# VectorE finishes the last four expert tiles, constant rows come by a transfer, and the rings of exponentials and of tile buffers grow, with new instruction orders

### Which function is being tuned?

```python
def reference(x, wq, wk_down, wv_down, wk_up, wv_up, wo, router_w, router_b, experts):
    x = x + 0.5 * ffn(layernorm(x), router_w, router_b, experts)
    x = x + attn(layernorm(x), wq, wk_down, wv_down, wk_up, wv_up, wo)
    x = x + 0.5 * ffn(layernorm(x), router_w, router_b, experts)
    return x

def ffn(tokens, router_w, router_b, experts):            # 8 experts of 128 x 128
    probs = softmax(tokens @ router_w.T + router_b)
    top_p, top_i = top_k(probs, 2)
    w = top_p / sum(top_p)
    y_all = einsum('nh,ehd->ned', tokens, experts)
    return sum_k(w_k * y_all[top_i_k])

def attn(x, ...):                                        # 8 heads of 128, 2 key/value heads
    q = x @ wq
    k, v = (x @ wk_down) @ wk_up, (x @ wv_down) @ wv_up   # latent width 32
    scores = where(causal, q @ k.T * 128 ** -0.5, lowest)
    return (softmax(scores) @ v) @ wo
```

### What was edited?

`NP` goes from 16 to 24 and `NTB` from 2 to 4. VectorE does the three adding steps of the last four tiles (the last chunk), as steps `f` in its order, and no longer GpSimd; their semaphores are `late_pair` and `late_done`. The last chunk is stored in two transfers of two tiles instead of one of four. The constant rows are no longer written by two memsets of VectorE in the middle of its order: one memset of 2 x 256 elements at its start is followed by one transfer that repeats it into both buffers. All five orders are new. The number of spare products is the same (24 pairs); where they stand in TensorE's order is new.

```diff
--- before.py
+++ after.py
@@ -61,8 +61,8 @@
 NST = 2
 MX, ST, OB, DB, FB = 0, 2, 4, 5, 6
 
-NP = 16
-NTB = 2
+NP = 24
+NTB = 4
 
 HALF = NE // 2
 STAT_STEPS = 2
@@ -70,6 +70,8 @@
 GATE_STEPS = 23
 N_DMA = 16
 WEIGHT_STEPS = 8
+UNITS_WIDE = 256
+UNITS_TIMES = 2 * NKV * T // UNITS_WIDE
 N_SPARE = 24
 SPARE = 2
 PEAK_STEPS = 9
@@ -84,6 +86,8 @@
 UNIT = {(u.f, u.n + i): u for u in UNITS for i in range(u.count)}
 TILES = [(u.f, u.n + i, t) for u in UNITS for i in range(u.count) for t in range(TC)]
 TILE = {k: i for i, k in enumerate(TILES)}
+STORES = [(n, 0, TC) for n in range(NN - 1)] + [(NN - 1, 0, TC // 2), (NN - 1, TC // 2, TC)]
+BY_POOL = len(TILES) - 4
 
 
 def quad_of(ls):
@@ -202,55 +206,54 @@
 
 
 PE_ORDER = steps(
...
-    "Y3d6Y6Y0Y7Y5Y2Y1Y3"
...
+    "d7d7Y7Y0Y1Y5Y6Y3Y2"
 )
 DVE_ORDER = (
...
-    "C"
...
+    "CCffCfCffff"
 )
 ACT_ORDER = (
...
 )
 POOL_ORDER = (
...
-    "FFFFFFFFFF"
...
 )
 SP_ORDER = (
...
-    "RROOOOOO"
...
+    "RROOOOOOO"
 )
 
 
@@ -302,6 +305,7 @@
         ident = sb("ident", [P, P])
         ident_b = sb("ident_b", [P, P], BF16)
         mask_qk = sb("mask_qk", [P, CH])
+        unit_rows = sb("unit_rows", [KROWS - MROW, UNITS_WIDE], FP16)
         masked = sb("masked", [P, 2, CH])
         mask_qk_b = sb("mask_qk_b", [P, P], BF16)
         ones = sb("ones", [P, DL])
@@ -399,6 +403,7 @@
         wo_loaded = sem("wo_loaded")
         const_step = sem("const_step")
         set_up = sem("set_up")
+        units_made = sem("units_made")
         units_set = sem("units_set")
         prep_pe = sem("prep_pe")
         prep_act = sem("prep_act")
@@ -428,6 +433,8 @@
         dve_picked = sem("dve_picked")
         pair_step = sem("pair_step")
         tile_done = sem("tile_done")
+        late_pair = sem("late_pair")
+        late_done = sem("late_done")
         stored = sems("stored", 4)
 
         k_done = sem("k_done")
@@ -536,6 +543,13 @@
             b, c = divmod(n, NC)
             return ap[bass.ds(b, 1)].rearrange("o (t p) d -> p (o t) d", p=P)[:, c * TC:(c + 1) * TC]
 
+        def wait_finished(engine, tile):
+
+            if tile >= BY_POOL:
+                engine.wait_ge(late_done, tile - BY_POOL + 1)
+            else:
+                need(engine, tile_done, tile + 1)
+
         block = ctx.enter_context(nc.Block())
 
         @block.sync
@@ -559,6 +573,9 @@
             sp.dma_start(wo_sb, wo.rearrange("(h d) n -> d h n", h=NH)).then_inc(wo_loaded, N_DMA)
             load(2)
             load(3)
+            sp.wait_ge(units_made, 1)
+            sp.dma_start(k_stack[MROW:KROWS].rearrange("k b g t -> k (b g t)").rearrange("k (a w) -> k a w", w=UNITS_WIDE),
+                         unit_rows[:].unsqueeze(1).to_broadcast([KROWS - MROW, UNITS_TIMES, UNITS_WIDE])).then_inc(units_set, N_DMA)
 
             def stack_keys(n, i):
 
@@ -587,14 +604,14 @@
                 sp.dma_start(q_stack[MROW + i:MROW + i + 1, c, g * NR:(g + 1) * NR, :],
                              (mT_hi, mT_lo)[i][:, Q % 2, :]).then_inc(m_row[Q % NQ], N_DMA)
 
-            def store(n):
-                sp.wait_ge(tile_done, TILE[1, n, TC - 1] + 1)
-                sp.dma_start(tokens(out, n), x2[:, n % 4]).then_inc(stored[n % 4], N_DMA)
+            def store(n, lo, hi):
+                wait_finished(sp, TILE[1, n, hi - 1])
+                sp.dma_start(tokens(out, n)[:, lo:hi], x2[:, n % 4, lo:hi]).then_inc(stored[n % 4], N_DMA)
 
             key_parts = product(range(NN), range(STACK_DMAS))
             query_parts = product(range(NN), range(NKV), range(STACK_DMAS))
             row_parts = product(range(NB * NQ), range(2))
-            loads, stores = iter(range(4, NN)), iter(range(NN))
+            loads, stores = iter(range(4, NN)), iter(STORES)
             for step in SP_ORDER:
                 if step == "K":
                     stack_keys(*next(key_parts))
@@ -605,9 +622,9 @@
                 elif step == "L":
                     load(next(loads))
                 elif step == "O":
-                    store(next(stores))
+                    store(*next(stores))
             for i in range(4):
-                sp.wait_ge(stored[i], NN // 4 * N_DMA)
+                sp.wait_ge(stored[i], sum(n % 4 == i for n, _, _ in STORES) * N_DMA)
 
         @block.gpsimd
         def _(pool):
@@ -696,7 +713,7 @@
                                         pattern=[[0, len(held)], [1, P]], channel_multiplier=-1).then_inc(cleared, 1)
 
             norms, to_clear = [iter(norm_steps(l, NORM_STEPS)) for l in range(3)], iter(DIAGONAL)
-            finishes = ((*tile, i) for tile in TILES for i in range(3))
+            finishes = ((*tile, i) for tile in TILES[:BY_POOL] for i in range(3))
             outputs, sums_to_make = iter(range(NB * NQ)), iter(EARLY_SUMS)
             for step in POOL_ORDER:
                 if step in NORMS:
@@ -784,7 +801,7 @@
                     act.wait_ge(y_done, 2 * tile + 1)
                     if t == 0:
                         act.wait_ge(gate_step[f], routed(f, n))
-                    need(act, tile_done, tile - NTB + 1)
+                    wait_finished(act, tile - NTB)
                 nc.scalar.activation(scaled[:, tile % NTB, i, :], home_of(("y", f, n, 2 * t))[:, i * D:(i + 1) * D],
                                      ACT.Copy, scale=gate_of(f, n, t)[:, i:i + 1]).then_inc(act_picked, 1)
 
@@ -872,6 +889,7 @@
             V = nc.vector
             for e in range(NE):
                 V.memset(rank[:, e:e + 1], float(NE - e)).then_inc(set_up, 1)
+            V.memset(unit_rows[:], -MUNIT).then_inc(units_made, 1)
             V.memset(ones[:], 1.0).then_inc(set_up, 1)
             V.memset(ones_row[:], 1.0).then_inc(set_up, 1)
             V.memset(rwT[:], 0.0).then_inc(set_up, 1)
@@ -1042,7 +1060,7 @@
                     dve.wait_ge(y_done, 2 * tile + 2)
                     if t == 0:
                         dve.wait_ge(gate_step[f], routed(f, n))
-                    need(dve, tile_done, tile - NTB + 1)
+                    wait_finished(dve, tile - NTB)
                 sums = [dve_sum[:, tile % NTB, i, :] for i in range(3)]
                 addends = [x_in(2 * f, n)[:, t, :], scaled[:, tile % NTB, 0, :], scaled[:, tile % NTB, 1, :], sums[0]]
                 if e == 1:
@@ -1052,6 +1070,24 @@
                 V.scalar_tensor_tensor(out=sums[e % 3], in0=home_of(("y", f, n, 2 * t + 1))[:, e * D:(e + 1) * D],
                                        scalar=gate_of(f, n, t)[:, HALF + e:HALF + e + 1], in1=addends[e],
                                        op0=ALU.mult, op1=ALU.add).then_inc(dve_picked, 1)
+
+            def finish_late(f, n, t, i):
+                tile = TILE[f, n, t]
+                pair, done = pair_sum[:, tile % 2], tile - BY_POOL
+                if i == 0:
+                    dve.wait_ge(dve_picked, (tile + 1) * HALF)
+                    dve.wait_ge(act_picked, (tile + 1) * HALF)
+                    if done < 2:
+                        dve.wait_ge(tile_done, tile - 1)
+                    V.tensor_tensor(pair, dve_sum[:, tile % NTB, 1:3], scaled[:, tile % NTB, 2:4], ALU.add)\
+                        .then_inc(late_pair, 1)
+                elif i == 1:
+                    dve.wait_ge(late_pair, 2 * done + 1)
+                    V.tensor_tensor(pair[:, 0], pair[:, 0], pair[:, 1], ALU.add).then_inc(late_pair, 1)
+                else:
+                    dve.wait_ge(late_pair, 2 * done + 2)
+                    V.tensor_tensor(x_out(f, n)[:, t, :], pair[:, 0], dve_sum[:, tile % NTB, 0], ALU.add)\
+                        .then_inc(late_done, 1)
 
             def reduce(m):
                 b, q, i, k, w, heads = MAXIMA[m]
@@ -1121,7 +1157,7 @@
             blocks, rows, joins = iter(range(NB * NM)), iter(range(NB * NQ)), iter(range(NN))
             merges, den_steps = (Q for Q in range(NB * NQ) if QUADS[Q % NQ][0]), product(range(NB * NQ), range(3))
             low_parts, sums_to_make = [product([l], range(NN)) for l in range(3)], iter(LATE_SUMS)
-            unit_rows = iter(range(2))
+            finishes = ((*tile, i) for tile in TILES[BY_POOL:] for i in range(3))
             for step in DVE_ORDER:
                 if step == "M":
                     reduce(next(blocks))
@@ -1157,8 +1193,8 @@
                     low_transposed(*next(low_parts[LOWS.index(step)]))
                 elif step == "h":
                     low_rest(next(rests))
-                elif step == "b":
-                    V.memset(k_stack[MROW:KROWS, next(unit_rows), :, :], -MUNIT).then_inc(units_set, 1)
+                elif step == "f":
+                    finish_late(*next(finishes))
 
         @block.tensor
         def _(pe):
@@ -1360,8 +1396,8 @@
             def scores(n):
                 b, q, held = score(n)
                 c, g = QUADS[q]
-                if n % NS == 0 and b < 2:
-                    pe.wait_ge(units_set, b + 1)
+                if n == 0:
+                    pe.wait_ge(units_set, N_DMA)
                 if n % NS == QSTART[q]:
```

(46 more changed lines are left out.)

5 lines of the change are left out of this document (4 added, 1 removed).

### Where does the old version spend its time?

One profiled execution on the slowest core, in us unless ns is written; L12 is line 12 of the kernel. 1 busy time (PEld: TensorE's weight loads), 2 busy tenths in 40 slices (PEclk: granted clock), 3 DMA queues, 4 the chain that ended last, 5 costly groups with the idle time before them and its releaser, 6 DMA issues. The chain is left out here.

```text
span 440.0 us, 10053 instructions
## 1 busy us (share of the span) xinstructions
PE 409.1 (93%) x3177; PEld 185.5 (42%) x3177; DVE 389.7 (89%) x1221; ACT 330.4 (75%) x752; POOL 356.0 (81%) x563
## 2 busy tenths in 40 slices
...
DMA packets 21125, 14.52 MB, mean 33 GB/s; under 512 B 2952, under 2 KB 20944, under 8 KB 21072
## 3 DMA queue, kind: packets, MB, share of 16 engines
...
## 5 line engine op out<-in xcount | busy, mean ns | idle before, releaser
L823 ACT ACTIVATE prob<-bank,exp_scale 128x512 f32<-128x512 f32 x288 | 190.4, 694 | 45.2 <-PE bank L1374 43.5
L1374 PE MATMUL bank<-q_stack,k_stack 98*128 98x512 f16 (+3 forms) x384 | 103.0, 327 | 3.0 <-ACT prob L823 2.7
L1350 PE MATMUL bank<-k_stack,q_stack 96*128 96x512 f16 (+3 forms) x384 | 100.1, 329 | 1.0 <-DMA k_stack<-k_lo 0.8
L522 POOL TENSOR_TENSOR sums<-sums,prob 128x1024 f32<-128x1024 f32 x42 | 98.9, 2362 | 0.0
L788 ACT ACTIVATE scaled<-bank,gate 128x128 f32<-128x128 f32 x256 | 80.8, 380 | 19.9 <-POOL x L678 12.1
L1072 DVE TENSOR_REDUCE m_part<-bank 128x1 f32<-128x512 f32 x128 | 83.4, 678 | 3.5 <-PE bank L1350 2.8
L695 POOL TENSOR_SCALAR_AFFINE_SELECT prob<-prob 128x256 f32<-128x256 f32 (+1 forms) x160 | 58.8, 381 | 31.2 <-ACT prob L823 30.9
L1394 PE MATMUL bank<-prob,v_lat 128*32 128x512 f32 (+3 forms) x768 | 80.1, 495 | 1.1 <-POOL prob L695 1.1
L1068 DVE CUSTOM_DVE_ANT_0 masked<-bank,mask_qk 128x384 f32<-128x384 f32 (+1 forms) x128 | 75.3, 611 | 5.0 <-PE bank L1350 4.6
L671 POOL TENSOR_TENSOR pair_sum<-dve_sum,scaled 128x256 f32<-128x256 f32 x64 | 48.6, 759 | 19.4 <-DVE dve_sum L1052 16.3
L1374 PEld LDWEIGHTS bank<-q_stack,k_stack 98*128 98x128 f16 x384 | 35.2, 97 | 60.3 <-ACT prob L823 33.9
...
## 6 DMA issues: line engine op xcount, KB each, us to landing
...
```

Source lines behind the costliest of these rows:

```text
L522: add(into, first if j == 1 else into, new, ALU.add).then_inc(late_step if summed_late(b, q) else sum_step, 1)
L823: nc.scalar.activation(prob[:, n % NP, :], bank[ST + n % NST][:], ACT.Exp, scale=exp_scale[:, 0:1]).then_inc(p_ready, 1)
L1350: last = mm(into[:, n * w:(n + 1) * w], q_stack[0:MROW, c, g * NR + r, (i % TC) * P:(i % TC + 1) * P], k_stack[0:MROW, b % 2, g, k:k + w], ...
L1374: last = mm(into[:, at:at + CH - off], k_stack[:, b % 2, g, j * P:(j + 1) * P], q_stack[:, c, g * NR + r, off:CH], start=at == 0, stop=Tru ...
```

### How fast was the old version?

| what | value |
| --- | --- |
| device time, median of 3 runs | 443.68 us (443.49 to 445.51) |
| the profiled execution: its time, and its span in the trace | 441.68 us, 440.0 us |
| TensorE matmul busy | 409.1 us (93%) |
| VectorE busy | 389.7 us (89%) |
| GpSimd busy | 356.0 us (81%) |
| ScalarE busy | 330.4 us (75%) |
| busy in 420 to 440 us: PE, DVE, ACT, POOL | 10.28, 13.18, 10.02, 15.14 of 20 us |
| PE busy in 100 to 200, 200 to 300, 300 to 360 us | 99.16, 99.65, 60.00 us |
| ACT idle before the exponentials (L823), for scores of PE | 43.5 us in 55 waits |
| ACT idle before `scaled` (L788), for POOL's `x` (L678) | 12.1 us in 14 waits |

### What happened to the run time?

Faster: a run takes 1.4% less time than it did.

| | us |
| --- | --- |
| before, median of 3 runs | 443.68 (443.49 to 445.51) |
| after, median of 3 runs | 436.91 (436.42 to 438.27) |
| ratio, 95% interval | 0.9861 (0.9818 to 0.9904) |
| span of the profiled execution, before and after | 440.0 and 434.9 |

The kernel is 1.4% faster. Timed again beside the experiments the ratio was 0.9889 (0.9870 to 0.9909), 437.8 against 442.66 us. The predicted time was 440.7 us.

The account below looks back on a forecast made before the run. The prediction took VectorE to limit the start, TensorE the middle, and ScalarE and GpSimd in turns the end. Its terms, 0.5 + 1.2 + 0.3 + 1.0 = 3.0 us, gave 440.7 us, between 436.5 and 444.2.

Parts of the forecast that it names:

- places for exponentials: Middle, where TensorE is the limit: 24 places only close gaps inside its busy time, about 0.5 us.
- the memsets: First memset leaves VectorE's path in the start, 1.2 us; second, at 96.8 us beside a nearly full TensorE, 0.3 us.
- the end: After the last gates: four buffers end ScalarE's waits, VectorE needs 8 us against some 9 us; 1.0 us gained.
- a little more: Last chunk's gates: GpSimd's backlog no longer holds their stretch; a small gain beyond the end's 1 us, no size given.
- strongest rival: End: VectorE's 3 us extra adding lands in full, new order gives nothing at start, 446 us; slower by over 0.5%: 0.12.

### Why was the prediction right, and what was wrong in its sum?

**The outcome.** The kernel went from 443.68 to 436.91 us (ratio 0.9861), and timed again from 442.66 to 437.80 us (0.9889). The main cause is the new orders of the five engines. With every part of the change but the old orders the kernel took 442.27 us against 442.37 before, nothing gained. With the old orders up to 380 us and the new ones behind it took 439.29 us against 442.66, two thirds of the whole gain. By the profiles of these two kernels, which are alike up to 380 us and 3.2 us apart at the end, the new orders do two things in the last 60 us. 2.0 us stand at the last chunk's first join product already: GpSimd normalises an attention output behind the finishing steps of one tile and not of two, at 380.55 and not at 384.01 us, and TensorE is spared a stop of 3.5 us. The other 1.2 us are behind it. That chunk's routing product comes 11.7 us after the join and not 14.1, because VectorE, GpSimd and ScalarE do its norm with fewer steps of older tiles between; of these 2.4 us the gates and the last sums, which now take longer, give 1.2 us back.

**What was luck.** The direction and the range were right, but the prediction took the gain to come from the parts, and the parts alone gave none. The time came out 3.8 us under the forecast and 0.4 us inside the range: the width of the range held it, not the sum.

**Term by term.** The prediction summed 3.0 us: 0.5 for places for exponentials, 1.5 for the memsets, 1.0 for the end.

- *The middle is TensorE's, and more places bring 0.5 us.* Right that they bring little: with 18 places the kernel took 437.15 us, with 24 places 437.99 us on the same chip, both with one load of `x` issued later. The new orders throughout can't run with the old 16, so what the first places are worth is not measured.
- *The memsets lie on VectorE's path; worth 1.2 us for the first and 0.3 us for the second.* Near for the first, and wrong for the second. With the memsets put back (and one load moved out of the way) the kernel took 441.06 against 437.99 us, 3.1 us. By the profiles the first cost 0.8 us and the second 3.4 us, of which 0.8 us was made good later. The step that failed is that the second runs beside a TensorE that is nearly full: at 102 to 104 us TensorE waited 0.92 and 0.46 us for reductions held up by it, and was then granted 0.53 of its clock in a stretch of 2.5 us. Without the load moved the memsets cost 2 us more: TensorE waited 3.5 us for the queries' rows, which are issued right behind a 256 KB load, and 0.8 us once the load stood behind them. These prices hold in the new orders; what the memsets cost in the kernel before is not measured.
- *The end is worth 1.0 us.* With the old orders this was near the trace: 31.4 us from the last chunk's first join product to the end, against 32.9 before. In the new orders the part is worth more. Putting GpSimd back on the last four tiles gave 440.07 us, a ratio of 0.9960 against 0.9889, 3.1 us (2.5 us by the profiles); one tile buffer fewer cost 2.9 us (0.9955). The prediction set 8 us of VectorE after the last gates against 9 us now; it was 8.5 against 8.7 us, 0.2 us and not 1. The step that failed is the other side of this comparison: it prices GpSimd with the backlog it had before, and the prediction held the backlog for "a little more". With GpSimd put back, the last gates are made at 424.9 us and GpSimd ends at 435.7 us, 10.9 us later, so earlier gates are only worth something if VectorE finishes. These terms can't be added, since each is measured with the rest in place.
- *What the sum did not hold at all* is the orders as a cause of their own. With the old ones TensorE stood 3.5 us for GpSimd's normalised output at 381.5 us, behind two finishing steps of 1.48 and 1.31 us, and ran at a lower clock at 18 us (0.50) and in 385 to 390 us (0.66). The same steps stood ahead of that output in the kernel before, and took 0.46 us each: with deeper rings VectorE came to its long additions earlier, and they met these steps in place of later ones.

**The way to the other side.** The prediction's strongest rival, VectorE's extra adding landing on the end in full for 446 us, did not come: from the gates to the last sum took 0.2 us less than before, though VectorE was busy to the end.

**What is open.** 1.8 us of the gain are made before 380 us. About 1 us of that is there at TensorE's first product for the maxima. A lower clock at 18 us, in both profiles with all parts and the old order there, would explain it; the kernel before has that order and keeps its clock, so the order alone is not the cause, and this was not tried by itself. Which letter of the orders brings the norm forward was not tried, nor the new orders of the last 60 us without the other parts.
